# Chunk 1's first gate and up quarters issued on ScalarE's queue

### What is the reference?

```python
# x: (128, 32, 256) f32; every sample has an adapter i8 in 0..7, a condition i in 1..198, an adapter i7 in 0..6
gate = x @ Wg + (x @ Ag[i8]) @ Bg[i8]          # Wg: 256 x 1024, rank 16
up   = x @ Wu + (x @ Au[i8]) @ Bu[i8]
h    = silu(gate) * up
x    = x + h @ Wd + (h @ Ad[i8]) @ Bd[i8]      # Wd: 1024 x 256
x    = x + einsum('bct,bcd->bdt', x, w1[i8]) + bias[i8][:, :, None]
x    = x + einsum('bct,bcd->bdt', x, w2[i])
x    = x + x @ W.T + ((x @ A[i7].T) @ Bm[i7].T) * scalings[i7]
```

### What does the change do?

The two transfers leave SyncE's list, whose other transfers keep their order, and stand in ScalarE's program behind the activation that loads its table and ahead of its first rounding. Destinations, sizes and semaphores stay.

```diff
@@ block.sync
                 sp.dma_start(raw_x[:, k], x_fm[:, k]).then_inc(d_x[k], 16)
                 sp.dma_start(raw_a[:, k], w_a[:, k]).then_inc(d_a[k], 16)
                 for c in range(2):
-                    if (c, k) == (0, 0):
-                        sp.dma_start(raw_c[:, 0, GATE:GATE + P], w_c[0][:, GATE:GATE + P]).then_inc(d_c0g, 16)
-                        sp.dma_start(raw_c[:, 0, UP:UP + P], w_c[0][:, UP:UP + P]).then_inc(d_ck[0][0], 16)
-                    else:
+                    if (c, k) != (0, 0):
                         sp.dma_start(by_half(raw_c[:, c, GATE:BG], k), by_half(w_c[c][:, GATE:BG], k)).then_inc(d_ck[c][k], 16)
@@ block.scalar
             act.wait_ge(s_ones, 1)
             nc.scalar.activation(silu_1[:], ones_r[:, 0:1].bitcast(F32), ACT.Silu)
+            act.dma_start(raw_c[:, 0, GATE:GATE + P], w_c[0][:, GATE:GATE + P]).then_inc(d_c0g, 16)
+            act.dma_start(raw_c[:, 0, UP:UP + P], w_c[0][:, UP:UP + P]).then_inc(d_ck[0][0], 16)
             for name in order[:order.index("c1")]:
                 split(name)
```

### What does the profiler show before the change?

How to read it: one execution, slowest core, us unless ns; L and a number is a source line. 1 busy time by engine, 2 the same in 40 slices (tenths; PEclk the granted TensorE clock), 3 DMA queues, 4 the chain that set the end, 5 groups by cost and what they waited for, 6 DMA issues and landing times.

```text
span 71.9 us, 954 instructions; the slowest of 8 cores (70.4 to 71.9 us)
## 1 busy us (share of the span) xinstructions
PE 67.4 (94%) x321; PEld 54.9 (76%) x321; DVE 44.0 (61%) x85; ACT 30.6 (43%) x55; POOL 27.2 (38%) x49
## 2 busy tenths in 40 slices
PE   5999799999999999999999999999999999999930
PEld 2365688778888888888888888888888888999910
DVE  0070774999978629359496099499896043854720
ACT  5230663968893433762641735330003030434730
POOL 3801778877888899999800000000000000000000
PEclk9999999999999999999999999999999999999998
DMA  0859899999999810000000000000000000000044
GB/s 0 230 88 284 174 271 316 297 309 315 325 305 346 307 61 8 0 0 0 0 5 0 0 0 5 9 0 0 0 0 0 0 0 0 0 0 0 0 151 141
DMA packets 4164, 7.09 MB, mean 99 GB/s; under 512 B 560, under 2 KB 2688, under 8 KB 4160
## 3 DMA queue, kind: packets, MB, share of 16 engines
q1 hardware_dynamic: 3696, 6.69, 29.5%
q0 software_dynamic: 320, 0.22, 2.8%
q10 hardware_dynamic: 144, 0.13, 0.5%
HBM read 6.51 MB, written 0.52 MB: 98 GB/s over the span
## 4 chain that ended last, share of the span: by engine, by line
PE 85%; DMA 8%; SPq 1%; ACT 1%; issue 0%
DMA raw_c<-w_c 8%; PE p_down L363 6%; PE p_down L361 6%; PE p_down L362 6%; PE p_up L410 4%; PE p_gate L409 4%; PE p_gate L410 4%; PE p_up L413 4%; PE p_gate L413 4%; PE p_up L409 4%; PE p_gate L361 3%; PE p_gate L362 3%; PE p_gate L363 3%; PE p_da L361 3%; PE p_da L362 3%; PE p_da L363 3%
## 5 line engine op out<-in xcount | busy, mean ns | idle before, releaser
L677 DVE TENSOR_TENSOR sg<-sg,p_up 128x512 f32<-128x512 f32 x8 | 5.5, 684 | 9.2 <-PE p_up L363 9.2
L615 DVE TENSOR_TENSOR c_l<-raw_c,c_h 128x896 fp32r<-128x896 f32 (+3 forms) x13 | 9.3, 733 | 2.4 <-ACT c_h L559 2.4
L312 POOL DMA_INDIRECT mix<-w,rows x8 | 9.0, 1125 | 2.4 <-issue 2.1
L559 ACT CAST c_h<-raw_c 128x896 fp32r<-128x896 f32 (+3 forms) x13 | 8.1, 648 | 3.5 <-DMA raw_c<-w_c 3.5
L586 ACT CAST h_h<-sg 128x512 fp32r<-128x512 f32 x8 | 5.0, 622 | 7.1 <-DVE sg L677 7.1
L582 ACT ACTIVATE sg<-p_gate 128x512 f32<-128x512 f32 x8 | 4.8, 597 | 7.3 <-PE p_gate L363 7.3
L361 PE MATMUL p_down<-h_h,d_h 128*128 128x512 f32 x16 | 6.2, 390 | 0.0
L363 PE MATMUL p_down<-h_l,d_h 128*128 128x512 f32 x16 | 6.2, 390 | 0.0
L362 PE MATMUL p_down<-h_h,d_l 128*128 128x512 f32 x16 | 6.2, 389 | 0.0
L681 DVE TENSOR_TENSOR h_l<-sg,h_h 128x512 fp32r<-128x512 f32 x8 | 5.7, 712 | 0.0
L409 PE MATMUL p_gate<-x_h,c_h 128*128 128x512 f32 x12 | 4.7, 389 | 0.0
(11 more groups left out here) (233 smaller groups left out, 176.5 us busy)
## 6 DMA issues: line engine op xcount, KB each, us to landing
raw_c<-w_c SPq DMA_DIRECT2D x6, 448.0 KB, 9.7
raw_d<-w_d SPq DMA_DIRECT2D x2, 576.0 KB, 16.5
raw<-w SPq DMA_DIRECT2D x1, 640.0 KB, 14.1
raw_x<-x_fm SPq DMA_DIRECT2D x2, 256.0 KB, 3.9
raw_c<-w_c SPq DMA_DIRECT2D x3, 128.0 KB, 5.3
raw_c<-w_c SPq DMA_DIRECT2D x2, 192.0 KB, 5.8
out<-yo SPq DMA_DIRECT2D x3, 128.0 KB, 2.0
raw_a<-w_a SPq DMA_DIRECT2D x2, 128.0 KB, 4.0
```

What stands on the lines that cost most here:

```text
L312: nc.gpsimd.indirect_dma_start(out=mixed[:, g, :], out_offset=None, in_=table, in_offset=bass.IndirectOffsetOnAxis(ap=rows[:, k, g:g + 1], ...
L559: nc.scalar.copy(hi, raw).then_inc(s_hi, 1)
L615: nc.vector.tensor_tensor(lo, raw, hi.bitcast(F32), ALU.subtract).then_inc(s_lo, 1)
L677: nc.vector.tensor_tensor(sg[:, c % 2], sg[:, c % 2], p_up[c % 2][:], ALU.mult).then_inc(s_h, 1)
```

### How long did it take before?

| what | value |
|---|---|
| time, median of 3 (lowest to highest) | 75.14 us (74.91 to 75.47) |
| the profiled execution: time / span of its slowest core | 73.97 us / 71.9 us |
| spans of the 8 cores | 70.4 to 71.9 us |
| busy share of the span: TensorE, VectorE, ScalarE, GpSimd | 94%, 61%, 43%, 38% |
| chain that ended last, by engine | TensorE 85%, DMA 8% |
| transfers `raw_c<-w_c` of 64 KB (2), 128 KB (3), median from issue to landing | 5.3 us, 5.3 us |
| transfers of x, 256 KB (2), and of the first factors, 128 KB (2) | 3.9 us, 4.0 us |

### What happened to the run time?

Run time went up by 3.3%.

The change made the kernel slower: median 77.25 us in 8 runs, against 74.64 us for the kernel before in 8 runs beside it. The ratio is 1.033, 95% interval 1.024 to 1.042. The difference of the medians is 2.6 us.

The account below looks back on a forecast made before the run. TensorE was taken to bound the kernel, a fixed 64.2 to 64.3 us behind the moment the gate quarter can be multiplied on the slowest core; 75.14 + 0.1 = 75.2 us, range 74.3 to 76.2.

Parts of the forecast that it names:

- The step that failed first: when the quarters are issued: ScalarE's queue at the start: gate quarter issued behind the activation, at 2.31 us in place of 1.73, 0.58 us later.
- The second: who is hurt: Gate quarter's transfer: no longer behind first x and first factors, but now sharing DMA with chunk 2's weights and x's second half.
- The third: the size: Start on the slowest core: most of the 0.58 us hidden behind queued transfers, net 0.1 us later, giving 75.2 us.
- a body of 64.2 to 64.3 us: TensorE from the first gate product of chunk 1 to the span's end: fixed at 64.2 to 64.3 us.
- the way to slower: Gate quarter shares with second half of x, lands at 8.24 not 7.22: 1.0 us more, 76.2 us; slower over 1% 0.27.

### Why was the prediction wrong?

The prediction was that nothing could be told, 75.2 us in a range of 74.3 to 76.2. Measured were 77.25 us against 74.64, ratio 1.033 (1.024 to 1.042).

**The main cause.** The early issue of the two moved transfers, the gate and up quarters, makes the first low-rank factors (`raw_a`) late, and TensorE multiplies these first. The rounding of the factors started at 5.69 us in place of 4.32 (mean of eight cores), TensorE stood idle for it for 2.31 us on one core in place of 1.16, and on three of the four cores that could be followed its products then ran at half the granted clock for a while. With all transfers on SyncE's queue but the quarters ahead of the factors, these were rounded at 6.86 us and the kernel took 78.18 us against 75.39, ratio 1.036. With the quarters issued early and SyncE's transfers behind the factors held back, the factors stayed late, 4.94 to 5.36 us in three profiles. A part of the loss may come from those later transfers, issued 0.95 us sooner: holding them gave 75.61 us against 75.39 on one chip, and on two others it lowered the mean span of a core by 0.35 and 0.40 us out of a loss of 1.04 and 0.86, with a standard error of some 0.3. That share stays open, and so does the size of the whole: when the changed kernel was run again on those two chips it took 75.39 and 76.00 us beside a median of 75.18, and 75.61 beside 74.90.

**The step that failed first: when the quarters are issued.** The prediction took the program's order for the order in time: behind the activation, which ends at 2.31 us, so 0.58 us later than before. They were issued at 1.08 and 1.50 us, during the table load, the gate quarter 0.65 us sooner than the 1.73 of before. (SyncE's later transfers went 0.95 us sooner, where 0.84 was reckoned.) The Trainium skill, "Perfetto Trace Analysis", section "Per-instruction lifecycle: what the profiler-reported window actually captures", says of ScalarE that its sequencer takes up the next instruction once it has pushed the last into a wait queue. This trace agrees, with the issue at 1.08 us and the table load from 0.82 to 2.10.

**The second: who is hurt.** The sum followed the quarters alone: on their own queue they no longer stand behind the first half of x and the first factors, and they share the engines with chunk 2's weights and the second half of x. The other side was left out: the first factors now share the engines with the quarters. On one core, from 3 to 5 us, SyncE's queue moved 0.17 MB in place of 0.22 while ScalarE's moved 0.09. The Trainium skill, "DMA: Bandwidth & Descriptors", section "Issuing engines are not separate DMA queues", says that transfers started by different engines run on the same 16 DMA engines and interleave. This trace agrees: in the mean of the cores the gate quarter took 3.3 us from issue to landing in place of 4.3, and the first factors 4.4 in place of 3.0. The gain was of no use. The gate quarter landed at 4.4 us in place of 6.1, but ScalarE rounds the first factors ahead of it, and its rounding started at 6.00 us in place of 6.09.

**The third: the size.** 0.1 us was forecast for the slowest core, on top of a body of 64.2 to 64.3 us from the first quarter product to the end that would not change. On a core that can be followed the loss was 2.6: 1.18 from the late start, 1.17 from six quarter products at 0.43 in place of 0.23 us apart, 0.25 for the rest. So the body did not hold: it was 74.2 - 8.58 = 65.6 us on that core, and 75.0 - 8.56 = 66.4 on core 5, the slowest that can be followed. The prediction had no term for the clock. With 14 products on constants ahead of the work in place of 8, which kept TensorE busy longer, the quarter products stood 0.23 us apart on all cores, and the kernel took 76.53 us against 75.39. One core shows the clock's price there: with its factors rounded at 6.29 us, later than the 6.05 of the changed kernel, it started on chunk 2 at 9.64 us in place of 10.96.

**What held.** Behind the low clock the body is nearly as before. From chunk 2's first product to the end the one core took 71.6 - 8.79 = 62.8 us before and 74.2 - 11.14 = 63.1 after. Core 5 took 64.0 in place of 62.9; 0.77 of this is a gap in front of 20.30 us for which the profile shows no wait, and its cause is open. And the way to slower that the prediction named, the quarter sharing with the second half of x and landing near 8.24 us, is real, but belongs to another kernel: with the quarters held until the activation had ended, issued at 2.35 us as the prediction had believed, they were rounded at 8.15 us in the mean, and the kernel took 77.98 us against 75.39, ratio 1.031. Had the issue come when the prediction said, it would have missed by about as much.

### What carries over to other kernels?

In this kernel the order in which the first transfers were issued set the order in which they landed, and a second queue added no lane: it took from what TensorE needed first. A piece that lands early gains nothing while the engines that take it must first take another that is late. Move a transfer to another engine's queue only after writing down the new moment of issue of every transfer, from the trace and not from the program's order, and ask which landing ends the first wait. When that wait gets longer, count the clock as well: the products behind it may run at half the rate.

### What did the runs show of the hardware?

- A transfer written behind an activation in ScalarE's program was issued 0.26 us into that activation's table load (1.08 against 0.82 us), 1.24 us before the activation ended. With a wait on the activation's end it went at 2.35 us.
- The granted clock went to 0.51 (window 8.5 to 11.1 us of core 3) after TensorE had done 0.44 us of work between 4.3 and 7.0, and from 11.98 us on the products stood 0.23 us apart again. On core 4, with 1.42 us of idle time, the first products behind it, from 6.17 to 8.89 us, took 0.45 us each and the next stood 0.43 us apart until 10.17 us, while the profile's granted clock read 1.00: the distance of the products is the safer sign. Cores 6 and 7, with 1.68 and 2.00 us of idle time, kept to 0.23. And the kernel before has such a stretch too: on core 6 the first four products took 6.71 - 4.87 = 1.84 us, 0.46 each.
- The first transfers took long: the first factors, 128 KB, took 5.3 us from issue to landing on core 3 after the change (issued 1.25, rounding at 6.59), when the DMA share was 0.56 from 4.3 to 7.0 us. What keeps the engines from being busy in that stretch was not found.
